# A vision tower kernel: routed items pipelined over their transposes, a fifth score bank, and weight products moved

### Which function is being tuned?

```python
h = tokens(x)                                    # patch embedding, 592 x 256
h = h + attention(layernorm(h))                  # 16 heads, low-rank q and kv, rope, causal softmax over 37 tokens
h = h + shared(n) + sum_top2 gate_e * expert_e(n) + n   # n = layernorm(h); 8 experts, 256 -> 1024 -> 256, gelu
h = h + scan(layernorm(h))                       # state space layer, 16 states, sequential over 37 tokens
h = h + shared(n) + sum_top8 gate_e * expert_e(n)       # 64 experts, 256 -> 128 -> 256, silu
```

### What does the change do?

- Routed items: item k's back transposes (`rows_back`) stand behind the first quarter of item k+1's up matmuls, and the next item's transposes behind the fourth of eight steps of the down result's second half. VectorE's copies follow that order. Before the first item a dummy item of zeros is transposed back, behind the last one its own rows. Back transposes and the row copy always take the long form.
- First item: SyncE waits for the up weights' landing, then loads the down weights, ahead of the wait for the gathered rows.
- Attention: score bank 1 is bank 6 in groups 1 and 3. Where it alternates, its mask is written at once, and only bank 0's exps and VectorE's subtraction are waited for. ScalarE's output copy comes behind the wide exp.
- The scan weight products leave the attention stage: the first two stand where five filler matmuls stood, ahead of the router's transposes; the third stands behind the last routed item. ScalarE copies them out instead of VectorE.

Left out below are the renamed helper for score banks and its uses, and the counts of the zeroing DMAs, which are three instead of two.

```diff
--- before.py
+++ after.py
@@ -423,6 +423,7 @@
+        ROWS_ZEROED = (16, 32)
...
@@ -459,9 +460,9 @@
 
             sp.wait_ge(pool_zeroed, 2)
             part = NIT0 * TS // SLOTS0
-            for s in range(SLOTS0):
-                sp.dma_start(rows_by_expert[s * part:(s + 1) * part].rearrange("(p r) d -> p r d", p=P),
-                             zeros[:, :].unsqueeze(1).broadcast_to([P, part // P, D])).then_inc(y_out[s], 16)
+            for s, (a, b) in ((0, (0, part)), (1, (part, part + 3 * P)), (1, (part + 3 * P, 2 * part))):
+                sp.dma_start(rows_by_expert[a:b].rearrange("(p r) d -> p r d", p=P),
+                             zeros[:, :].unsqueeze(1).broadcast_to([P, (b - a) // P, D])).then_inc(y_out[s], 16)
             for s in range(2):
                 sp.dma_start(w1s[:, s, 0:W1U], A["w1"][NR1 + s, :, 0:W1U]).then_inc(w1up_in[s], 16)
                 sp.dma_start(w1s[:, s, W1U:W1C], A["w1"][NR1 + s, :, W1U:W1C]).then_inc(w1dn_in[s], 16)
...
@@ -471,8 +472,9 @@
             sp.wait_ge(items_ready, 1)
             experts = [sp.value_load(items[0:1, s:s + 1], min_val=1, max_val=E0 - 1) for s in range(SLOTS0)]
             sp.dma_start(w0up[:, 0], A["w0up"][experts[0]]).then_inc(up_in[0], 16)
+            sp.wait_ge(up_in[0], 16)
+            sp.dma_start(w0dn[:, 0], A["w0dn"][experts[0]]).then_inc(dn_in[0], 16)
             sp.wait_ge(xe_in[0], 32)
-            sp.dma_start(w0dn[:, 0], A["w0dn"][experts[0]]).then_inc(dn_in[0], 16)
             sp.dma_start(w0up[:, 1], A["w0up"][experts[1]]).then_inc(up_in[1], 16)
             sp.dma_start(w0dn[:, 1], A["w0dn"][experts[1]]).then_inc(dn_in[1], 16)
 
...
@@ -481,7 +483,7 @@
 
             def store_item(k, s):
                 sp.wait_ge(sorted_out, 16 * NTILE * K0)
-                sp.wait_ge(y_taken, k + (2 * NE + 1))
+                sp.wait_ge(y_taken, k + (2 * NE + 2))
                 sp.dma_start(by_expert[k].rearrange("j p d -> p j d"),
                              ysb[:, s, :].rearrange("p (j d) -> p j d", j=2)).then_inc(y_out[s], 16)
 
...
@@ -566,6 +568,10 @@
 
         KV_BANK = (0, 6, 7, 5, 1)
         WO_BANK = (6, 6, 6, 0, 1)
+        V_BANK = (4, 5, 7)
+
+        def score_bank(g, j):
+            return 6 if j == 1 and g in (1, 3) else j
 
         def rope_buffer(k):
             return rt_c if k % 3 == 2 else rt[:, k % 3]
...
@@ -792,11 +798,11 @@
                 if g == 0:
                     keep_v(1)
                     keep_v(2)
-                if g >= 2:
-                    keep_output(g - 2)
                 if g:
                     keep_transposed(2 * g - 1, (0,))
                 exps(2 * g + 1)
+                if g >= 2:
+                    keep_output(g - 2)
                 if g == NG - 1:
                     nc.scalar.activation(rms[:, :], ssq[:, :], ACT.Sqrt, bias=RMS_EPS, scale=1.0 / R_KV)
                 keep_transposed(2 * g)
...
@@ -807,6 +813,13 @@
             layernorm(1)
             act.wait_ge(route0_step, 1)
             nc.scalar.activation(lg0[:, :, :], lg0[:, :, :], ACT.Exp).then_inc(r0_exp, 1)
+            act.wait_ge(dtw_mm, 2)
+            act.wait_ge(dve_zeroed, 2)
+            nc.scalar.copy(dtlow_w[:, :], PS[0:R_DT, 5, 0:D]).then_inc(dtw_ready, 1)
+            for w in range(2):
+                last = nc.scalar.copy(bc_w[:, :, 32 * w:32 * w + NS],
+                                      PS[:, 5, D:D + 4 * NS].rearrange("p (k w n) -> p k w n", k=2, w=2)[:, :, w, :])
+            last.then_inc(dtw_ready, 1)
             for f in range(FT0):
                 z = f % 2
                 act.wait_ge(up_mm, f + 1)
...
@@ -826,6 +839,8 @@
                 gelus(i, TS)
             with act.Fori(big, iters0) as i:
                 gelus(i, TSS)
+            act.wait_ge(dtw_mm, 3)
+            nc.scalar.copy(dt_w[:, :, :].rearrange("p k n -> p (k n)"), PS[:, 5, :]).then_inc(dtw_ready, 1)
 
             nc.scalar.activation(rms[:, :], ssq[:, :], ACT.Sqrt, bias=RMS_EPS, scale=1.0 / R_KV)
             layernorm(2)
...
@@ -1105,21 +1121,6 @@
                 dve.wait_ge(h_attn, t + 1)
                 step(nc.vector.bn_stats(stats[:, t, :], h[:, t, :]))
 
-            def keep_scan_weights(g):
-                if g == 0:
-                    dve.wait_ge(dtw_mm, 1)
-                    nc.vector.tensor_copy(dtlow_w[:, :], PS[0:R_DT, 7, 0:D]).then_inc(dtw_ready, 1)
-                if g == 1:
...
@@ -1134,7 +1135,6 @@
                 if g:
                     keep_transposed(2 * g - 1)
                 invert_sums(2 * g)
-                keep_scan_weights(g)
                 if g >= 4:
                     add_attention(g - 4)
                 invert_sums(2 * g + 1)
@@ -1252,6 +1252,8 @@
                 link(nc.vector.tensor_reduce(gate_k[:, k, :], rank[:, :, :], AX.X, ALU.add))
             iters0 = dve.value_load(items[0:1, ITERS_AT:ITERS_AT + 1], min_val=2, max_val=PAIRS0 + 1)
             big = dve.value_load(items[0:1, BIG_AT:BIG_AT + 1], min_val=1, max_val=PAIRS0)
+            nc.vector.memset(yT[:, :, :], 0.0).then_inc(yT_ready, 2)
+
             def keep_rows(s, width):
                 nc.vector.tensor_copy(xeT[:, s, :, 0:width],
                                       PS[:, 7, 0:2 * TS].rearrange("p (c n) -> p c n", c=2)[:, :, 0:width]).then_inc(xeT_ready, 1)
...
@@ -1266,23 +1268,26 @@
                                                    h[0:ROWS[t], t, :], ALU.add)
                 last.then_inc(y_taken, 1)
 
+            def keep_item(i, s):
+                dve.wait_ge(yback_mm, i * SLOTS0 + (s + 1))
+                dve.wait_ge(y_out[1 - s], i * 16 + 16)
+                nc.vector.tensor_copy(ysb[:, 1 - s, :], PS[0:HS, 6, :]).then_inc(y_taken, 1)
+
             def keep_sums(i, width):
                 for s in range(SLOTS0):
+                    keep_item(i, s)
                     for c in range(2):
                         dve.wait_ge(y_mm, i * (SLOTS0 * 2) + (NE + 2 * s + c + 1))
                         nc.vector.tensor_copy(yT[:, c, 0:width], PS[:, 4 + c, 0:width]).then_inc(yT_ready, 1)
-                    dve.wait_ge(xeT_mm, i * SLOTS0 + (s + 2))
-                    keep_rows(1 - s, TS if s == 1 else width)
-                    dve.wait_ge(y_out[s], i * 16 + 16)
-                    dve.wait_ge(yback_mm, i * SLOTS0 + (s + 1))
-                    for j, n in enumerate(PART[width]):
-                        last = nc.vector.tensor_copy(ysb[0:n, s, j * D:(j + 1) * D], PS[0:n, 6, j * D:(j + 1) * D])
-                    last.then_inc(y_taken, 1)
+                        if c == 0:
+                            dve.wait_ge(xeT_mm, i * SLOTS0 + (s + 2))
+                            keep_rows(1 - s, TS if s == 1 else width)
 
             with dve.Fori(0, big) as i:
                 keep_sums(i, TS)
             with dve.Fori(big, iters0) as i:
                 keep_sums(i, TSS)
+            keep_item(iters0, 0)
             dve.wait_ge(y_taken, 2 * NE)
             def add_late(t):
                 dve.wait_ge(late_mm, t - LATE[0] + 1)
...
@@ -1731,17 +1736,21 @@
                 for ab in range(2):
                     for j in range(4):
                         r = slice(32 * j, 32 * j + 32)
-                        last = mm(PS[0:rows, j, m * GR:m * GR + rows], qk[r, 0, m, ab, c0:c0 + rows], qk[r, 1, m, ab, c0:c0 + rows],
+                        last = mm(PS[0:rows, score_bank(g, j), m * GR:m * GR + rows], qk[r, 0, m, ab, c0:c0 + rows], qk[r, 1, m, ab, c0:c0 + rows],
                                   start=False, stop=m == 3 and ab == 1)
                 return last
 
             def next_scores(g):
+                other = score_bank(g, 1) != score_bank(g - 1, 1)
+                if other:
+                    scores_start(g, (1,))
                 pe.wait_ge(exp_ready, 3 * g - 2)
                 scores_start(g, (0,))
                 pe.wait_ge(s_shift, g)
                 scores_start(g, (2, 3))
-                pe.wait_ge(exp_ready, 3 * g - 1)
-                scores_start(g, (1,))
+                if not other:
+                    pe.wait_ge(exp_ready, 3 * g - 1)
+                    scores_start(g, (1,))
                 for m in range(4):
                     last = scores_of(g, m)
                 last.then_inc(s_mm, 1)
...
@@ -1805,31 +1814,24 @@
 
             def scan_low_weights():
                 for e in range(2):
-                    last = mm(PS[0:R_DT, 7, 0:D], w_x[:, e, 0:R_DT], w_inT[:, e, :], start=e == 0, stop=e == 1)
+                    last = mm(PS[0:R_DT, 5, 0:D], w_x[:, e, 0:R_DT], w_inT[:, e, :], start=e == 0, stop=e == 1)
                 last.then_inc(dtw_mm, 1)
 
             def scan_bc_weights():
                 for k in range(2):
                     for e in range(2):
-                        last = mm(PS[:, 6, k * 2 * NS:(k + 1) * 2 * NS], w_inT[:, e, k * P:(k + 1) * P], w_x[:, e, R_DT:R_DT + 2 * NS],
```

(51 more changed lines are left out.)

38 lines of the change are left out of this document (15 added, 23 removed).

### What did one profiled run look like?

How to read it: one execution, slowest core, us unless ns; L and a number is a source line. 1 busy time by engine, 2 the same in 40 slices (tenths; PEclk the granted TensorE clock), 3 DMA queues, 4 the chain that set the end, 5 groups by cost and what they waited for, 6 DMA issues and landing times. The chain is left out here.

```text
span 414.3 us, 8297 instructions
## 1 busy us (share of the span) xinstructions
PE 393.2 (95%) x2734; PEld 301.8 (73%) x2742; DVE 252.3 (61%) x642; ACT 140.5 (34%) x357; POOL 159.4 (38%) x130
## 2 busy tenths in 40 slices
PE   8999999988999899999999999989999999999993
PEld 5766658666778799999997656556657787788862
DVE  0548977875673012211147699998788766565646
ACT  1050047876432011112211995553501133333310
POOL 3006845451015510100065049995000157765550
PEclk9999999999899999999999999999999999999998
DMA  7865069000117976787236024440103778877563
GB/s 259 253 153 177 2 191 369 2 3 4 57 20 268 372 265 240 255 293 282 70 89 201 22 86 143 118 120 8 60 2 92 213 213 221 236 201 197 104 154 123
DMA packets 32320, 63.62 MB, mean 154 GB/s; under 512 B 6206, under 2 KB 19949, under 8 KB 29981
## 3 DMA queue, kind: packets, MB, share of 16 engines
q1 hardware_dynamic: 26717, 51.88, 39.0%
q0 software_dynamic: 5280, 11.03, 10.7%
q10 hardware_dynamic: 288, 0.26, 0.2%
HBM read 50.53 MB, written 12.63 MB: 152 GB/s over the span
## 5 line engine op out<-in xcount | busy, mean ns | idle before, releaser
L2099 PE MATMUL PS<-xT,w1s 128*128 128x384 f32 (+2 forms) x192 | 53.0, 417 | 0.1
L1273 DVE COPY scratch<-PS 128x144 f32<-128x144 f32 (+1 forms) x16 | 5.0, 320 | 64.7 <-PE PS L1937 64.7
L2099 PEld LDWEIGHTS PS<-xT,w1s 128*128 128x128 f32 x192 | 33.1, 190 | 12.1 <-DMA w1s<-in_w 0.5
L672 POOL DMA_INDIRECT scratch<-xg,idx_nxt x18 | 18.0, 998 | 60.3 <-DVE idx_nxt L1543 39.6
L1371 DVE TENSOR_TENSOR_SCAN scratch<-scratch,PS 128x592 f32<-128x592 f32 x30 | 38.9, 1360 | 0.0
L2009 PE MATMUL PS<-scratch,ident 128*128 128x384 f32 (+1 forms) x136 | 38.1, 423 | 0.7 <-POOL scratch L663 0.7
L1937 PE MATMUL PS<-scratch,w0dn 128*128 128x144 f32 (+1 forms) x256 | 35.5, 296 | 1.6 <-issue 1.6
L1928 PE MATMUL PS<-scratch,w0up 128*128 128x144 f32 (+1 forms) x256 | 35.9, 299 | 0.9 <-DVE scratch L1256 0.3
L1928 PEld LDWEIGHTS PS<-scratch,w0up 128*128 128x128 f32 x256 | 34.2, 190 | 3.1 <-DVE scratch L1256 1.8
L822 ACT ACTIVATE scratch<-PS 128x288 f32<-128x288 f32 (+1 forms) x32 | 13.8, 430 | 65.4 <-PE PS L1928 62.2
L1937 PEld LDWEIGHTS PS<-scratch,w0dn 128*128 128x128 f32 x256 | 34.3, 190 | 1.9 <-issue 1.9
(11 more groups left out here) (343 smaller groups left out, 757.3 us busy)
## 6 DMA issues: line engine op xcount, KB each, us to landing
w0dn<-in_w0dn SPq DMA_DIRECT2D x9, 1024.0 KB, 5.4
w0up<-in_w0up SPq DMA_DIRECT2D x9, 1024.0 KB, 6.1
w0dn<-in_w SPq DMA_DIRECT2D x16, 384.0 KB
scratch<-rows_c SPq DMA_DIRECT2D x14, 296.0 KB, 3.3
by_expert<-zeros SPq DMA_DIRECT2D x2, 1920.0 KB, 13.3
w1s<-in_w SPq DMA_DIRECT2D x14, 256.0 KB
w1s<-in_w SPq DMA_DIRECT2D x14, 128.0 KB
w0up<-in_patchesT SPq DMA_DIRECT2D x6, 296.0 KB, 4.3
```

The source lines that it names most:

```text
L2099: last = mm(PS[:, (2 * n if bank is None else bank) + j, 0:width], w1s[:, s, w:w + F1], xT[:, c, c0:c0 + width], start=c == 0, stop=c == 1)
```

### How long did it take before?

| | |
|---|---|
| median of 3 runs | 415.61 us (415.36 to 416.84) |
| the profiled execution | 416.02 us, of which its span is 414.3 us |
| busy in the span: PE, DVE, POOL, ACT | 95%, 61%, 38%, 34% |
| granted TensorE clock, mean | 0.993 of 2.4 GHz |

### What was predicted before the run?

TensorE was taken to bound the routed loop, and a ring of engines through ScalarE and GpSimd the attention stage. Loop -2.37 and attention -0.9 made -3.3 us from the 415.61 median: 412.3 us, range 410.3 to 415.3.

### Did it help?

The edit saved 0.61% of the run time.

The changed kernel takes 412.70 us (median of 12 executions, 410.99 to 415.28) against 415.31 (12, 412.95 to 419.62): a ratio of 0.9939, 95% interval 0.9916 to 0.9963. So the change saves 1.9 to 2.6 us, just about the 0.5% that can be told from nothing. The forecast was 412.3, range 410.3 to 415.3. Medians and ranges here are over all executions, ratios and their intervals leave out the slow ones, those more than 1.5% above the fastest of the same kernel.

What follows compares the result with a forecast made beforehand.

Steps and rivals of the forecast that it cites:

- Attention, forecast -0.9 with head 0: Attention groups gain 0.9 us, bounds -0.3 and -1.5; the router's head changes by zero, bounds 0 and +0.6.
- dt weights: Attention stage: removing these weight products from TensorE, ahead of masks and scores, counts 0.5 us, from 0.43 to 0.6.
- fifth bank: Attention stage: masks go before ScalarE's last exp and scores start earlier; 0.2 us taken of a possible 0.6.
- output copy: Attention stage: ScalarE's copy of 0.40 us goes behind the next exp; some 0.2 us, counting 0 to 0.4.
- Rival (a): Attention gives nothing, since the ring through GpSimd is the floor and removed work was cover: 413.2 us, chance 0.16.
- The loop, forecast -2.37: Routed loop with its tail: transposes moved inside matmul streams cover TensorE's waits, giving -2.37 us on the late tiles' start.
- the one on the first item: First routed item: the hole's release keeps its time at 140.25, so the item ends 1.44 us earlier; bounds -1.0 and -2.8.
- Rival (c): First item's hole goes too, because the earlier down load brings forward what releases that gelu: 410.9 us, chance 0.10.
- A pair: Routed loop: two short items take 17.42 us instead of 18.23, -0.81 each, three times: -2.43.
- The tail: Behind the last routed item: copy wait 0.57, back transposes 0.44, dt weights 0.88; late tiles start 1.89 us after the down stream.
- Rival (b): Routed loop's waits return, xeT's copy or the third item's gather being late: 413.9 us, 414.5 with little attention gain; chance 0.16.
- Rival (d): Granted clock falls to 1.2 GHz for a whole attention group cycle and longer at the router: 418.3 us, chance 0.09.

Runs made afterwards that it cites:

- before_again: The kernel before the change, nothing edited, profiled and timed once more: 414.89 us, ratio 1.0006.
- after_again: The changed kernel, nothing edited, measured once more: 412.83 us, ratio 0.9954.
- dt_in_hole: The changed kernel with the dt weights ahead of the last item's back transposes, in bank 4: 412.97 us, ratio 0.9944.
- router_filled: The changed kernel with one wide filler matmul added behind each of the router's first and third tiles: 414.21 us, ratio 0.9979.
- one_bank: The changed kernel without the fifth score bank, bank 1 in every group with the old waits: one execution, 416.46 us.
- loop_only: The kernel before with only the routed loop's new order: 413.86 us, ratio 0.9974.
- no_loop: The changed kernel with the old routed loop order and the old first down load: 414.21 us, ratio 0.9978.
- all_but_dn: The changed kernel with the first down load put back behind the wait for the gathered rows: 413.44 us, ratio 0.9975.
- dn_only: The kernel before with only the first item's down load moved ahead of the wait for the gathered rows: 414.5 us, ratio 0.9979.
- dn_late: The kernel before with the first item's down load placed behind the second slot's up load: 416.17 us, ratio 1.0044.
- before_third: The kernel before the change, nothing edited, profiled and timed a third time: 416.21 us, ratio 1.0037.

### Why was the prediction right, and where it was not?

The time and the sign were right, and the range held it. The sum behind it was right in one part and too large in the other: the stages that the change moves give -1.4 us, not -3.3. That the median came within 0.4 us of the forecast is in part luck.

**Attention, forecast -0.9 with head 0: right in sum.** In profiles without a fall in the stage it is 76.37 against 75.52, -0.85. Inside, two terms were off and cancelled. Up to the last output projection (99.26 after, 101.39 in before_again, less the 28.59 and 29.55 us at which rope began) the gain is 71.84 - 70.67 = 1.17. Then low and bc weights take 102.20 - 100.28 = 1.92 us (forecast 1.7) where five fillers stood; from the last projection to the router's transposes it is 102.20 - 99.26 = 2.94 us against 103.39 - 101.39 = 2.00 in before_again, 0.94 more. A wait of 0.57 for VectorE behind these transposes takes up most of it, and 0.32 comes back. Of the shares, dt weights 0.49 (forecast 0.5), fifth bank 0.23 (0.2) and output copy 0 to 0.2 (0.2) came out; the forecast had put the leaving of the low and bc weights at nothing for this stage, and it gave 0.58 - 0.36 = 0.22. Rival (a), that the ring through GpSimd is the floor, was right about where it would end: TensorE's waits for the product grew from 2.5 to 4.8 us. Part of what TensorE was freed of went into waiting.

**The loop, forecast -2.37: mechanism right, size wrong.** Against before_again it is 11.66 + 66.08 = 77.74 to 11.22 + 66.00 = 77.22: -0.52. The step that failed is the one on the first item. It took 14.03 us as the kernel's own length and let the hole's release keep its time: -1.44. The item without the accident has 11.66, so the step gives -0.44. That is 1.00 of the missing 1.85 us. Rival (c) had the hole gone, but by the earlier down load, and it is gone without that load too. I had the warning in hand, since no view named what the gelu waited for; a stall without a releaser, seen in one execution, should have gone into the range and not into the sum.

The other 0.85 is small terms, nearly all of one sign, that add up to 0.87 (the rest of the loop differs by 0.02 between before and before_again):
- A pair is 17.53, not 17.42: three times 0.11. Its four sets of transposes, from their starts to the next, take 0.44 + 0.51 + 0.44 + 0.34 = 1.73 (forecast 1.54), its matmuls 15.80 (15.88). The set at 159.21 is the dearer one: 0.51, where I had taken the 0.33 of the earlier trace rows.
- The savings were counted as three whole pairs. The last of the short items had no wait for xeT behind it, so 11.64 + 3 x 18.23 = 66.33 exceeds the 66.06 that stage took: 0.27 too much.
- The tail is 206.71 - (203.50 + 1.0) = 2.21 us, against 1.89: wait for the copy 205.08 - 204.50 = 0.58 (forecast 0.57), back transposes 0.57 (0.44), dt weights 1.06 (0.88). The dt matmuls ran at 0.265 us each, not at the 0.22 of the late tiles' matmuls of the same width.
- The second item did 0.05 better (11.20; forecast 11.25).

Rival (b), returning waits, did not occur: xeT's cover of 0.15 us held in every item, and the only wait for VectorE left is the 0.40 behind the last. The down load left 125.82 - 120.75 = 5.07 us behind the up load, where before_again has 5.98, so 0.9 earlier, within the 0 to 1 of the forecast, and no profile shows more than 0.2 us from it: no row of before_again has TensorE waiting for that load. SyncE's queue after the change:

```profile
120.75 0.37 SPq L474 DMA_DIRECT2D w0up<-in_w0up  x1
125.82 0.34 SPq L476 DMA_DIRECT2D w0dn<-in_w0dn  x1
```

**Whether there is more than the stages show.** Undisturbed stages give -0.85 - 0.07 - 0.52 = -1.4 us (the 0.07 is within the early stage's scatter); the medians give -1.9 and -2.6. The intervals of the two ratios reach from -3.3 to -0.5 and from -3.5 to -1.5 us, so the first holds the -1.4 and the second just misses it. The clock may make up part of the difference. Over 228 executions, those of all kernels that were timed more than once, less two of 568 and 1381 us, a fit of the time on the kernel and on the mean granted clock gives -0.23 us for each +0.001 of clock (standard error 0.02). Kernels that have the new attention stage ran at a mean of 0.9920 (71 executions; 0.9907 to 0.9932 by kernel), those with the old one at 0.9901 (157; 0.9882 to 0.9917): 0.0019 x 230 = 0.44 us. But within the one comparison that holds after_again, dt_in_hole and router_filled it is 0.9915 (36) against 0.9912 (29), which is worth under 0.1 us. So a share of the clock in the gain is not shown. Rival (d), which had the clock fall more, is not borne out: the mean is no lower, and a fall inside the attention stage was seen in one profile only, one_bank's at 91 to 95 us. The fall at 107 to 112 us is in seven of the eight profiles with the new stage and in two of the six with the old one, but that need not be the kernel's doing: it goes with a short input loading, as the last section shows.

The fit also gives each kernel's time at equal clock, less that of before (each +-0.7), beside what its stages say (attention and head, first item, rest of the loop; for router_filled also the 0.26 of its fillers):

| | stages | at equal clock |
|---|---|---|
| loop_only | -1.7 | -1.4 |
| no_loop | +0.2 | -0.1 |
| all_but_dn | -1.3 | -1.3 |
| after, after_again | -1.4 | -1.7, -2.1 |
| dt_in_hole | -1.9 | -2.0 |
| router_filled | -1.0 | -1.3 |
| dn_only | 0 | -0.6 |
| dn_late | +1.6 | +1.5 |
| before_third | 0 | +0.7 |

All agree within the uncertainty, the second value of after_again (0.7 from its stages) and the 0.7 of before_third at its edge. Whether the down load alone gives anything on average stays open: it is -0.6 here for dn_only, and all_but_dn lies 0.4 to 0.8 above the changed kernel, of the same sign, but its stages show at most 0.2. The loop's order carries the gain. The attention part takes 0.85 there, 0.23 of it by the fifth bank, and the moved dt weights cost 1.1 behind the loop, so moving the weight products loses about as much as it gains without the cover that dt_in_hole gives it.

Of the forecast's own tests: pair near 17.4 (17.53), cycle 6.5 (6.43), granted clock of 1.00 from 60 to 105 us (it was), transposes inside the streams (they are): right. Late tiles 1.9 us behind the down stream: 2.2. "The wait for GpSimd's product grown by what the scores gained" was named as a sign of failure and did come: 2.3 us more of waiting. The second item's start was to come at 143 to 144 less attention's gain and came at 140.71, earlier than any term allows: the hole was gone, input loading was 0.67 shorter, the early stage 0.31, and the item's own 0.44.

### What carries over to other kernels?

Before a stall enters a sum, find the row that releases it; one that no row explains may belong to that execution alone, and a second profile of the same kernel settles it for the price of one run. Work moved out of a stage that another engine bounds comes at full price where it lands, unless it lands in a wait: put it in front of an instruction that waits, not behind it. When the gain is near the scatter, measure stage lengths between fixed instructions (here they repeat to 0.1 us, where the untouched last 200 us scatter by 3.3), and look at the granted clock before comparing times.

### What was not expected of the hardware?

**The clock falls in one execution of a program and not in the next.** The same program, before, had a fall at 107 to 112 us in one profile of three and another at 277 to 280 us in a different one. After the change, in the first profile:

```profile
107.00:108.00 1.00, 1.00 (x4) 0.69 (x3) 0.65 (x4) 0.98 (x5) 0.00 (x0) 0.53 0.00 0
108.00:109.00 1.00, 1.00 (x3) 0.69 (x3) 0.96 (x3) 0.94 (x1) 0.00 (x0) 0.50 0.02 8
...
151.91:169.44 17.53, 17.53 (x146) 17.36 (x145) 3.67 (x8) 3.29 (x8) 0.97 (x3) 1.00 0.81 279
```

The fall follows twenty router matmuls of 8 columns and reaches into the wide up matmuls, which run at 1.2 GHz for over 3 us; it costs 7.98 - 6.54 = 1.4 us. It goes with how long input loading took in that execution. In eight profiles with this fall the first rope matmul started at 28.49 to 29.26 us, in the five without it at 29.55 to 30.08; one_bank, at 29.55 and with another fall before it, had it. The two sets mix kernels with both attention stages. This is an association in fourteen executions; no run was made on its cause.

**Transposes inside a dense stream did not lower the clock.** The last row above is one short pair with its sixteen transposes at a granted clock of 1.00. The Trainium skill, TensorE: Matmul & The Clock Gate, "Part 4: PE-mode transpose", says that transposes do not count as busy in the same way for the clock; here, spread as four among eight to twenty-four matmuls, they went with no fall of the clock within the items in any profile.

**A program is not the same twice, beyond its interval.** The unchanged kernel came out at 1.0037 (1.0002 to 1.0073) against itself, while its first repeat gave 1.0006 (0.997 to 1.0042).
